# Graph attention: one key transfer per head, a second queue for the first spreads, three outputs moved into the last groups, and the last sums behind the attention

**Profile.** How to read it: one execution, slowest core, us unless ns; L and a number is a source line. 1 busy time by engine, 2 the same in 40 slices (tenths; PEclk the granted TensorE clock), 3 DMA queues, 4 the chain that set the end, 5 groups by cost and what they waited for, 6 DMA issues and landing times.

```text
span 1150.2 us, 48053 instructions
## 1 busy us (share of the span) xinstructions
PE 1119.3 (97%) x20608; PEld 873.3 (76%) x20608; DVE 875.3 (76%) x1610; ACT 871.3 (76%) x1121; POOL 1010.7 (88%) x1160
## 2 busy tenths in 40 slices
PE   5799999999999999999999999999999999999997
PEld 3578787777878777777877878778787787877876
DVE  5687777877788777887778777788778877777783
ACT  2687877878787887778778787787877778778783
POOL 3699988999789988899888998889988999888896
PEclk9799999999999999999999999999999999999999
DMA  7641514514143242333333232331414415135101
GB/s 229 183 109 32 125 29 114 137 40 112 36 125 103 48 103 76 93 94 76 76 96 100 67 92 59 120 95 48 112 48 112 114 38 123 28 81 135 40 3 56
DMA packets 70353, 100.88 MB, mean 88 GB/s; under 512 B 10496, under 2 KB 36352, under 8 KB 70144
## 3 DMA queue, kind: packets, MB, share of 16 engines
q1 hardware_dynamic: 70144, 97.82, 32.4%
HBM read 22.28 MB, written 8.39 MB: 27 GB/s over the span
## 4 chain that ended last, share of the span: by engine, by line
PE 89%; POOL 5%; SPq 2%; DMA 1%; DVE 1%; issue 1%; ACT 0%; DVEq 0%; ACTq 0%
PE scores L352 25%; PE work L367 22%; PE work L390 18%; PE work L308 10%; PE work L316 5%; PE work L328 5%; PE work L382 3%; POOL pair_sum L669 2%; SPq L206 2%; POOL ring L661 1%; POOL quad_sum L672 1%; PE work L301 1%; DMA k<-split 1%; POOL key_sum L675 1%; DMA bk_sb<-in_L_gnn_bk_dram 0%
## 5 line engine op out<-in xcount | busy, mean ns | idle before, releaser
L517 DVE CUSTOM_DVE_ANT_0 ring<-scores,mask 128x1024 f32<-128x1024 f32 x512 | 601.7, 1218 | 119.1 <-PE scores L352 117.9
L616 ACT COPY probs_t<-work 128x1024 f32<-128x1024 f32 x256 | 260.4, 1017 | 179.9 <-PE work L367 179.9
L367 PEld LDWEIGHTS work<-ident,ring 64*128 64x128 f32 x8192 | 327.0, 139 | 81.0 <-issue 28.6
L352 PE MATMUL scores<-k,q 64*128 64x512 f32 x2048 | 372.5, 441 | 9.9 <-DMA k<-ring 9.2
L661 POOL TENSOR_SCALAR ring<-ring,rowmin 128x1024 f32<-128x1024 f32 x256 | 288.3, 1126 | 77.4 <-DVE rowmin L517 77.1
L367 PE MATMUL work<-ident,ring 64*128 64x64 f32 x8192 | 344.5, 224 | 2.6 <-DVE split L484 1.8
L669 POOL TENSOR_TENSOR pair_sum<-probs_t 128x512 f32<-128x512 f32 x256 | 329.2, 1286 | 0.0
L606 ACT ACTIVATE ring<-ring,rowmin 128x1024 f32<-128x1024 f32 x256 | 291.4, 1140 | 14.3 <-DVE rowmin L517 14.3
L618 ACT ACTIVATE probs_t<-work 128x1024 f32<-128x1024 f32 x256 | 262.8, 1027 | 23.5 <-PE work L367 23.2
L390 PE MATMUL work<-probs_t,v 128*32 128x128 f32 x8192 | 248.9, 274 | 0.0
L390 PEld LDWEIGHTS work<-probs_t,v 128*32 128x32 f32 x8192 | 228.2, 111 | 0.0
(11 more groups left out here) (41 smaller groups left out, 657.1 us busy)
## 6 DMA issues: line engine op xcount, KB each, us to landing
q<-split SPq DMA_DIRECT2D x248, 128.0 KB, 2.7
k<-split SPq DMA_DIRECT2D x240, 128.0 KB, 2.8
xh<-in_x_dram SPq DMA_DIRECT2D x32, 256.0 KB, 4.3
res<-in_x_dram SPq DMA_DIRECT2D x32, 256.0 KB, 3.0
out_dram<-res SPq DMA_DIRECT2D x32, 256.0 KB, 2.2
mask<-in_adj_dram SPq DMA_DIRECT2D x8, 512.0 KB, 6.5
k<-ring SPq DMA_DIRECT2D x16, 128.0 KB, 2.8
q<-ring SPq DMA_DIRECT2D x8, 128.0 KB, 2.7
```

The lines of the kernel that those rows point to most:

```text
L352: mm = pe.matmul(scores[u % 2][:, r * QH:(r + 1) * QH], q4[half][rows, j, qt * P:(qt + 1) * P], k4[g][rows, j, part, :], start=(part == 0) ...
L367: mm = pe.transpose(banks[:, r, t * QP:(t + 1) * QP], ring[rows, u % RING, t * P:(t + 1) * P], ident[rows, rows])
L517: dve.tensor_tensor_reduce(ring[:, slot, :], scores[u % 2][:, :], mask[:, half * QT + qt, :], 1.0, 3.4e38, ALU.add, ALU.min, rowmin[:, slo ...
L616: act.copy(dst, work[WORK_OF[j]][:, :, :]).then_inc(block_taken, 1)
```

**Old kernel.**

- time, median of 3 runs: 1150.55 us (1150.34 to 1151.2)
- profiled execution: 1152.24 us, span 1150.2 us
- PE busy: 1119.3 us (97%)
- POOL busy: 1010.7 us (88%)
- DVE busy: 875.3 us (76%)
- ACT busy: 871.3 us (76%)
- PE, share of the chain that ended last: 89%
- mean granted TensorE clock: 0.991

**Computes.**

```python
h = jnp.maximum(_layernorm(x, axis=-1), 0.0)
q = (h @ Wq + bq).reshape(b, n, H, HD)      # k and v alike
scores = jnp.einsum('bqhd,bkhd->bhqk', q, k) / jnp.sqrt(jnp.float32(HD))
scores = scores + (1.0 - adj)[None, None, :, :] * -1000000000.0
attn = softmax(scores, axis=-1)
out = jnp.einsum('bhqk,bkhd->bqhd', attn, v).reshape(b, n, d)
return x + out @ Wo + bo
```

**Change tried.**

- A head's keys are spread by one transfer in place of two: both parts together, 4 KB in a row for each partition. Queries keep two. The counts that the semaphores wait for follow.
- For the first three operands, SyncE issues heads 0 and 2, and ScalarE heads 1 and 3 after its share of the projections. The transfers of the second half of the adjacency matrix follow on SyncE as before.
- VectorE scales Wq and bq after all four quarters of x are normalised, not after the first two.
- In the last batch, output (0, 0) moves from group 14 to 13, (0, 1) from 15 to 14, and (1, 0) from behind the last attention to group 15. An output product waits only for the groups it reads. The residual rows for (1, 0) and (1, 1) get their bias on GpSimd in groups 14 and 15.
- The last group's attention goes to a bank of its own and no longer waits for the scaling of the group before; its row sums are formed behind its attention. sum_inv has two buffers.

```diff
@@ -37,3 +37,4 @@
     SCALE = -float(HD) ** -0.5
-    REP = 2 * HG * DMA
+    SPREAD = {"k": HG * DMA, "q": 2 * HG * DMA}
+    FIRST_HEAD = 4 * DMA
 
@@ -49,3 +50,5 @@
             [("v", (0, 0), 1)], [("v", (0, 1), 1)], [("o", (0, 0), 0)], [("o", (0, 1), 0)]]
-    AFTER = [("o", (1, 0)), ("o", (1, 1))]
+
+    LAST = PREP[:13] + [[("o", (0, 0), 0)], [("o", (0, 1), 0)], [("o", (1, 0), 0)]]
+    AFTER = ("o", (1, 1))
 
@@ -73,3 +76,3 @@
 
-        return [(w, a, off) for w, a, off in PREP[n]
+        return [(w, a, off) for w, a, off in (LAST if last else PREP)[n]
                 if not (first and (off < 0 or off == 0 and (w, a) in FIRST) or last and off > 0)]
@@ -101,3 +104,3 @@
         key_sum = sb("key_sum", [P, 2, HG, 2, QP])
-        sum_inv = sb("sum_inv", [P, P])
+        sum_inv = sb("sum_inv", [P, 2, P])
         ones = sb("ones", [P, HD])
@@ -122,4 +125,5 @@
         product_bank, h_bank = work[0][:, 0, :], work[0][:, 1, :]
+        attention_bank, sums_bank = work[1][:, 0, 0:P], work[1][:, 1, 0:P]
+        last_attention_bank, last_sums_bank = work[0][:, 1, 0:P], work[0][:, 1, P:2 * P]
         first_banks = [work[i][:, r, :] for i in range(2) for r in range(2)]
-        last_banks = dict(zip(AFTER, (work[0][:, 0, :], work[0][:, 1, :])))
         WORK_OF = (0, 1, 0, 1)
@@ -180,3 +184,8 @@
 
-            return REP * (4 * b + (count + i) // 2 - (len(FIRST_SPLIT) + i) // 2)
+
+
+            of_turn = [(w, a) for (w, a), at in NTH["qk"].items() if at % 2 == i]
+            per_batch = sum(SPREAD[w] for w, _ in of_turn)
+            here = sum(SPREAD[w] for w, a in of_turn if NTH["qk"][(w, a)] <= count)
+            return b * per_batch + here - sum(SPREAD[w] for w, a in of_turn if (w, a) in FIRST_SPLIT)
 
@@ -190,19 +199,19 @@
 
-        block = ctx.enter_context(nc.Block())
+        def spread_head(eng, b, what, arg, j, done):
 
-        @block.sync
-        def _(sp):
-            def spread_head(b, what, arg, j, done):
+            rows = split_for(b, what, arg)[j * HD:(j + 1) * HD, :, :].bitcast(F32)
+            if what == "k":
 
-                rows = split_for(b, what, arg)[j * HD:(j + 1) * HD, :, :].bitcast(F32)
+                dst = k4[arg[0]][arg[1] * QP:(arg[1] + 1) * QP, j, :, :].rearrange("p t n -> p (t n)")
+                src = rows.rearrange("p t n -> p (t n)").unsqueeze(1).broadcast_to([HD, 2, 2 * QH])
+                eng.dma_start(dst.bitcast(F32), src).then_inc(done, DMA)
+            else:
                 for r in range(2):
-                    if what == "k":
+                    dst = q4[arg % 2][r * 2 * HD:(r + 1) * 2 * HD, j, :]
+                    eng.dma_start(dst.bitcast(F32), rows).then_inc(done, DMA)
 
-                        dst = k4[arg[0]][arg[1] * QP:(arg[1] + 1) * QP, j, r, :]
-                        src = rows[:, r, :].unsqueeze(1).broadcast_to([HD, 2, QH])
-                    else:
-                        dst = q4[arg % 2][r * 2 * HD:(r + 1) * 2 * HD, j, :]
-                        src = rows
-                    sp.dma_start(dst.bitcast(F32), src).then_inc(done, DMA)
+        block = ctx.enter_context(nc.Block())
 
+        @block.sync
+        def _(sp):
             def spread(b, what, arg):
@@ -214,3 +223,3 @@
                 for j in range(HG):
-                    spread_head(b, what, arg, j, spread_done[turn(what, arg)])
+                    spread_head(sp, b, what, arg, j, spread_done[turn(what, arg)])
 
@@ -221,7 +230,6 @@
 
-            def load_res(b, half):
-                for p in range(2):
+            def load_res(b, half, p):
 
-                    wait_for(sp, y_stored[p], DMA * (2 * b + half))
-                    sp.dma_start(res[:, p, :, :], quarter_view(x, b, 2 * half + p)).then_inc(res_loaded[p], DMA)
+                wait_for(sp, y_stored[p], DMA * (2 * b + half))
+                sp.dma_start(res[:, p, :, :], quarter_view(x, b, 2 * half + p)).then_inc(res_loaded[p], DMA)
 
@@ -250,9 +258,7 @@
 
-            for heads in ((0, 1), (2, 3)):
-                for what, arg in FIRST_SPLIT:
-                    if heads[0] == 0:
+            for what, arg in FIRST_SPLIT:
 
-                        wait_for(sp, split_ready, nth(0, what, arg))
-                    for j in heads:
-                        spread_head(0, what, arg, j, first_spread[j])
+                wait_for(sp, split_ready, nth(0, what, arg))
+                for j in (0, 2):
+                    spread_head(sp, 0, what, arg, j, first_spread[j])
 
@@ -273,3 +279,4 @@
                     store_y(b - 1, 1, 1)
-                load_res(b, 0)
+                for p in range(2):
+                    load_res(b, 0, p)
                 spread(b, "q", 3)
@@ -280,4 +287,8 @@
                 store_y(b, 0, 0)
+                if last:
+                    load_res(b, 1, 0)
                 store_y(b, 0, 1)
-                load_res(b, 1)
+                if not last:
+                    load_res(b, 1, 0)
+                load_res(b, 1, 1)
 
@@ -323,3 +334,3 @@
 
-                    wait_for(pe, attn_ready, GROUPS * b + QT * (HALVES + half + 1))
+                    wait_for(pe, attn_ready, GROUPS * b + QT * (HALVES + half) + 2 * (pair + 1))
                     for t in range(2):
@@ -345,3 +356,3 @@
 
-                    pe.wait_ge(first_spread[j], 2 * len(FIRST_SPLIT) * DMA)
+                    pe.wait_ge(first_spread[j], FIRST_HEAD)
 
@@ -371,7 +382,4 @@
 
-            def attend(b, n):
+            def add_sums(b, n, bank):
 
-                g = n // (GROUPS // G)
-                wait_for(pe, block_taken, U * b + HG * (n + 1))
-                wait_for(pe, v_ready, nth(b, "v", (g, 1)))
                 wait_for(pe, sums_added, len(LATE) * (GROUPS * b + n + 1))
@@ -381,11 +389,17 @@
                         slot = (HG * n + j) % SUMS
-                        mm = pe.matmul(work[1][j * HD:(j + 1) * HD, 1, 0:P],
-                                       rowsum[:, slot:slot + 1].broadcast_to([P, HD]), ident[:, :], start=True, stop=True)
+                        mm = pe.matmul(bank[j * HD:(j + 1) * HD, :], rowsum[:, slot:slot + 1].broadcast_to([P, HD]),
+                                       ident[:, :], start=True, stop=True)
                     else:
-                        mm = pe.matmul(work[1][j * HD:(j + 1) * HD, 1, 0:P], ones[:, :],
-                                       key_sum[:, n % 2, j, :, :], start=True, stop=True)
+                        mm = pe.matmul(bank[j * HD:(j + 1) * HD, :], ones[:, :], key_sum[:, n % 2, j, :, :],
+                                       start=True, stop=True)
                 mm.then_inc(summed, 1)
+
+            def attend(b, n, bank):
+
+                g = n // (GROUPS // G)
+                wait_for(pe, block_taken, U * b + HG * (n + 1))
+                wait_for(pe, v_ready, nth(b, "v", (g, 1)))
                 for t in range(TILES):
                     for j in range(HG):
-                        mm = pe.matmul(work[1][j * HD:(j + 1) * HD, 0, 0:P], v_sb[g][:, t, j * HD:(j + 1) * HD],
+                        mm = pe.matmul(bank[j * HD:(j + 1) * HD, :], v_sb[g][:, t, j * HD:(j + 1) * HD],
                                        probs_t[:, n % 2 * HG + j, :, t, :], start=(t == 0), stop=(t == TILES - 1))
@@ -444,6 +458,5 @@
                     wait_for(pe, block_taken, U * b + u + 4)
-                    if n > 0:
-                        attend(b, n - 1)
-                    elif not first:
-                        attend(b - 1, GROUPS - 1)
+                    if n > 0 or not first:
+                        add_sums(b - (n == 0), (n - 1) % GROUPS, sums_bank)
+                        attend(b - (n == 0), (n - 1) % GROUPS, attention_bank)
 
@@ -451,6 +464,6 @@
                 batch(b, b == 0, b == B - 1)
-            wait_for(pe, attn_ready, GROUPS * B - 1)
-            attend(B - 1, GROUPS - 1)
-            for what, arg in AFTER:
-                prep_product(B - 1, what, arg, last_banks[what, arg])
+            attend(B - 1, GROUPS - 1, last_attention_bank)
+            add_sums(B - 1, GROUPS - 1, last_sums_bank)
+            prep_bank_free(B - 1, "o", (1, 0))
+            prep_product(B - 1, *AFTER, product_bank)
 
@@ -511,3 +524,3 @@
                     for done in first_spread:
-                        dve.wait_ge(done, 2 * len(FIRST_SPLIT) * DMA)
+                        dve.wait_ge(done, FIRST_HEAD)
 
@@ -519,9 +532,9 @@
 
-            def scale_attention(b, n):
+            def scale_attention(b, n, attention=attention_bank, sums=sums_bank):
 
                 wait_for(dve, summed, GROUPS * b + n + 1)
-                dve.reciprocal(sum_inv[:, :], work[1][:, 1, 0:P]).then_inc(inv_ready, 1)
+                dve.reciprocal(sum_inv[:, n % 2, :], sums).then_inc(inv_ready, 1)
                 wait_for(dve, inv_ready, GROUPS * b + n + 1)
                 wait_for(dve, attended, GROUPS * b + n + 1)
-                dve.tensor_tensor(attn_t[:, n // QT, n % QT * P:(n % QT + 1) * P], work[1][:, 0, 0:P], sum_inv[:, :],
```

(39 more changed lines are left out.)

**Outcome.** New time over old: 1.0016, so close to no change.

| | before | changed |
|---|---|---|
| median | 1150.25 us (1149.23 to 1152.5, 18 runs) | 1152.12 us (1150.64 to 1153.7, 18 runs) |
| ratio | 1 | 1.0016, 95% interval 1.0009 to 1.0023 |
| traced execution, span | 1150.2 us | 1149.2 us |
| its own time | 1152.24 us | 1151.0 us |

The change makes the kernel 0.16% slower, about 1.9 us. The two traces alone would say the opposite: the changed span is 1.0 us shorter. So the traces are read for where time moves, and the ratios for how much.

The account below looks back on a forecast made before the run. The start was taken as bound by issue, then DMA bytes, the middle by TensorE (no change), the end by GpSimd's last key sums. 1150.5 less 4 (start) and 2 (tail) gave 1144.5 us, range 1141.0 to 1148.0.

Parts of the forecast that it names:

- an earlier head 3 at the start: Start: head 3's scores, at 33.76 us before, were put at 29.5 us, a gain of 4 us.
- a shorter tail: End of the last batch: one output product and a wait leave, a product and a bias enter; net gain 2 us.
- The step that failed: Start, after issuing ends near 24 us: 3.1 MB of spreads need about 12 us of full engines; head 3 at 29.5 us.
- the rival: Start and tail: mask and next x take half the DMA engines, tail's gain is eaten; 1150 us, no separate chance given.
- the product: Tail: one output product, half of 3.72 us, leaves the end.
- the wait: Tail: the last attention no longer waits 2.13 us for key sums.
- a product in group 13: Tail: a product of 1.99 us enters group 13, where TensorE idles about 0.5 us; costs 1.5 us.
- a bias on GpSimd: Tail: a bias of 1.27 us comes ahead of GpSimd's last key sums, which now set the end.

**Why the prediction was wrong.**

The prediction was 1144.5 us: 4 us from an earlier head 3 at the start and 2 us from a shorter tail. The kernel takes 1152.12 us, 0.16% more than before (interval 0.09 to 0.23%).

**The main cause is the start.** With the change's start alone, and the old end, the kernel took 1153.53 us, ratio to the kernel before 1.0028 (1.0016 to 1.0039), some 3.2 us lost. The second queue finishes SyncE's share of the first spreads early, so SyncE issues the mask's second half (2 MB), Wo and the next x from 23.7 us on and not from 31 us, while ScalarE's queue still has head 3's operands to send. They share the DMA engines: head 3's last key transfer, issued at 27.0 us, landed 9.5 us later, and its scores started at 36.5 us and not at 33.8. Holding those loads until all heads had landed, with the two queues kept, brought the kernel to 1147.84 us (0.9977, interval 0.9967 to 0.9987); putting all first spreads back on one queue, with the loads behind them by order, brought 1148.77 us (0.9979, interval 0.9971 to 0.9988). Key transfers in two halves again, with two queues, did not help (1153.58 us).

**The step that failed** is how long head 3 waits for the DMA engines. The prediction took issuing as the limit before and bytes as the limit afterwards: 3.1 MB of spreads at 257 GB/s (213 GB/s over a share of 0.83), about 12 us of full engines, and head 3 at 29.5 us. It let the mask start at 22 us, beside head 3, without charging its bytes to head 3. That is the larger error. From the first query issue to head 3's scores 4.8 MB went through the engines where 3.1 MB had before, and it took 19.3 us where it had taken 15.6. The smaller error is the rate. With the bulk loads held back, the spreads alone moved 196 GB/s at a share of 0.86, which makes an estimated 228 GB/s at full share and not 257, and head 3 started at 32.9 us, 14.7 us after the first query issue. So even without the mask in the way the start had less than 1 us to gain by head 3, and not 4. The prediction named the rival, the mask and x taking half of the engines, but stopped it at "near 33 us as before". It had no floor there: one queue had kept the mask behind the spreads, and that order was lost.

The Trainium skill, page "DMA: Bandwidth & Descriptors", section "Issuing engines are not separate DMA queues", says that transfers issued by different engines run on the same 16 DMA engines and interleave, and that several issuers save only the sequencer's issue time. By that rule a second queue could not have given the spreads more than the engines had left. The runs agree that the two queues share: four query issues on SyncE took 4.47 us beside ScalarE's, also with the mask held, against 2.46 us with one queue, so that here even the issue time was not fully saved.

**The early loss is not given back.** The timeline had the changed kernel 0.97 us late at group 0 and 2.26 us from group 5 on, to the last batch. GpSimd works almost without a pause from about 40 us on and sets when group 5 comes: about 60 us after head 3's scores in every trace in which TensorE waited for it. From the first query issue to group 5's reciprocal passed 79.2 us in the changed kernel and 79.1 with its start alone, against 75.9 before and 75.4 with the new end alone. These differences of 3.2 to 3.8 us fit the 3.2 us of the timed run.

**The tail was right in sign, too large in size.** With the tail alone the kernel took 1149.06 us, ratio 0.9989 (0.9981 to 0.9998), about 1.3 us for a predicted 2. The prediction's own terms, 1.86 for the product and 2.13 for the wait, less 1.5 for a product in group 13 and 1.27 for a bias on GpSimd, add up to 1.2 and not to the 2 it wrote. That they meet the measured size is luck: two of them are wrong and cancel. With both tails at full clock, the new one reaches the last reciprocal 1.2 us later (27.8 us behind the fifth from the end, 26.6 before). Behind the last reciprocal it is 2.45 us shorter (6.7 us, 9.2 before): about 1.6 us is the product, and 0.8 us comes from the attention, which no longer stands between the sums and the scaling. So the wait was worth 0.8 us and not 2.13, since the key sums themselves come no earlier.

The 1.2 us in front has two causes side by side, which the prediction had added up. On TensorE the product moved into group 13 makes that group 8.37 us long where it was 7.22, and the last attention ends 27.2 us behind the fifth reciprocal from the end. GpSimd does not feel the product, it works back to back there. It is delayed by the bias: what it does before the bias comes as early as without it, and behind the bias the last pair sums begin 22.1 us after that reciprocal, 20.9 in the old end; the inputs of the first of them had been ready for 0.5 us when the bias began. The last key sums end at 27.3 us. So both engines are 1.2 us late and meet within 0.1 us: the price is paid once. Moving only one of the two away would by this trace gain at most 0.1 us; no run tried it.

**What the trace of before hid.** It showed the last attention at 3.53 us, at a granted clock of 0.66. With that the tail would have gained 3.2 us. The trace of the new start with the old end had the same wait of 2 us, full clock and 1.96 us, and the timed runs fit the smaller gain.

Open: what scaling Wq later brought by itself, and how the loss divides among mask, Wo and x, was not tried. The first query issue lies at 17.2 to 18.8 us in the five traces with the late scaling, and at 18.2, 19.4 and 21.5 us in the three with the early one; single traces differ too much to give it a size.

**What to carry to other kernels.**

- A single queue also keeps an order. Before a second one is added, list what stands behind the critical transfers on the first: it will start earlier and share the engines with them. Here a wait ahead of the bulk loads turned a time ratio of 1.0016 to the kernel before into 0.9977.
- Forecast the landing of the last critical transfer by all bytes in flight, its own and the others'. Parallel issues brought nothing here once the DMA share was near 1.
- Before the costs of two moved pieces of work are added, ask whether they lie on the same path. Here 1.15 us more on TensorE and 1.2 us more on GpSimd ran side by side, and the last reciprocal came 1.2 us later, not 2.4.
- Where parts of a change lie far apart, time each alone: here the start alone at 1.0028 and the tail alone at 0.9989 give the whole, 1.0016. One trace of a kernel may be off by more than the effect, so compare the trace's own time with the median first.

**What the runs showed of the hardware.**

- SBUF to SBUF spreads with 4 KB rows used slightly more DMA time for the same bytes than with 2 KB rows: between 60 and 1120 us the DMA share was 0.34 in the four traces with single key transfers and 0.32 in the four with two, at 82 GB/s in all. A key transfer of 256 KB landed in 4.9 us (median of 120), one of 128 KB in 2.8 us (of 240). It cost nothing there: from group 5 to the fifth reciprocal from the end passed 1018.3 us in the kernel before and in the changed one.
- What full DMA engines moved depended on what was in flight: 181 to 239 GB/s at shares of 0.97 and 0.98 in the changed kernel between 18 and 26 us, when spreads were most of it, and 375 GB/s at a share of 1.01 in the kernel before between 34 and 38 us, with the mask, Wo and the next x loading from DRAM. A rate read in one stretch does not carry over to another.
- The same wait of TensorE of about 2 us ahead of the last attention was followed by a fall of the clock in two executions (granted 0.66 between 1138 and 1143 us, 0.57 between 1142 and 1146 us; 3.53 and 3.38 us for the attention) and by full clock in a third (1.00; 1.96 us).
